# Layout in DRAM of the rounded output weights: one 8 KB row per partition and load

### What is the reference?

```python
x = layernorm(u + butterfly_ssm(u))            # low rank, 2048 -> 64 -> 2048
def bit_linear(x, w, b):
    gamma_w = clip(mean(abs(w)), 1e-5, None)
    w_dq = clip(round(w / gamma_w), -1, 1) * gamma_w   # ternary weights
    x_dq = clip(round(x * 127 / max|x|), -128, 127) / (127 / max|x|)
    return x_dq @ w_dq.T + b
gate = silu(bit_linear(x, gate_w, gate_b))     # 2048 -> 8192
val = bit_linear(x, val_w, val_b)              # 2048 -> 8192
out = layernorm(x + bit_linear(gate * val, out_w, out_b))   # 8192 -> 2048
```

### Which lines change?

`oq_scr` gets another order of its dimensions. Before, a load picked for each partition 8 pieces of 1 KB, one from each of 8 blocks; a store wrote 7 KB in one piece per partition. Now a load reads 8 KB in one piece per partition, and a store writes 7 pieces of 1 KB per partition. Buffers, waits, order of issue and bytes stay.

```diff
-    oq_scr = nc.dram_tensor("oq_scr", [NH // 2, 128, NPR, 1024], FP8,
+    oq_scr = nc.dram_tensor("oq_scr", [NPR, 4, 128, 8, 1024], FP8,
                             kind=scr_kind).ap()
...
             e.dma_start(
-                oq_scr[b].rearrange("p q d -> p (q d)"),
-                oqb[b % 2][:, 0:NPR, :].rearrange("p q d -> p (q d)")
+                oq_scr[:, b // 8, :, b % 8, :].rearrange("q p d -> p q d"),
+                oqb[b % 2][:, 0:NPR, :]
             ).then_inc(st_oq[b % 2], 16)
...
         def load_ow(w):
-            b = w % 4 * 8
             if w >= NOW:
                 e.wait_ge(p_ch, w - NOW + 1)
             if w < 4:
                 for i in range(2):
                     e.wait_ge(st_oq[i], 16 * 4 * (w + 1))
             e.dma_start(owb[w % NOW],
-                        oq_scr[b:b + 8, :, w // 4 % NPR, :]
-                        .rearrange("b p d -> p b d")
+                        oq_scr[w // 4 % NPR, w % 4, :, :, :]
                         ).then_inc(d_ow[w % NOW], 16)
```

### What did one profiled run look like?

The page is one execution under the profiler, slowest core; times in us unless marked ns, Lnnn a source line. Parts: engine busy times, 40 slices in busy tenths (PEclk is TensorE's granted clock), DMA queues, the critical chain, the costliest instruction groups (busy, mean ns, idle before and its releaser), DMA issues.

```text
span 3078.4 us, 33275 instructions; the slowest of 8 cores (3042.2 to 3078.4 us)
## 1 busy us (share of the span) xinstructions
PE 2888.2 (94%) x13004; PEld 1347.0 (44%) x13004; DVE 1442.4 (47%) x1178; ACT 1263.2 (41%) x1126; POOL 72.5 (2%) x20
## 2 busy tenths in 40 slices
PE   7999599998999999999999998999769879989998
PEld 4555344443444444444444443444324334434443
DVE  2443422222344444444588867887554634335101
ACT  3566556666344444444344444554322322122101
POOL 0212200000000000000000000000000000000000
PEclk7677699999999999999999999999889989989999
DMA  6999689999677767767698988995878898697654
GB/s 217 313 311 315 224 290 320 329 333 317 219 247 251 265 242 252 272 238 252 206 319 289 294 274 271 312 303 187 247 233 260 248 309 276 208 284 239 222 188 150
DMA packets 238666, 809.88 MB, mean 263 GB/s; under 512 B 14128, under 2 KB 129136, under 8 KB 166128
## 3 DMA queue, kind: packets, MB, share of 16 engines
q1 hardware_dynamic: 203696, 740.65, 73.1%
q10 hardware_dynamic: 34816, 67.12, 7.2%
HBM read 648.33 MB, written 159.38 MB: 262 GB/s over the span
## 4 chain that ended last, share of the span: by engine, by line
PE 63%; DMA 22%; DVE 5%; DVEq 3%; issue 2%; ACT 2%; SPq 1%; POOL 0%; ACTq 0%; POOLq 0%
PE pA L672 20%; PE pB L672 20%; PE pA L708 9%; PE pB L708 8%; DMA wst<-h_scr 4%; DMA park<-sg_scr 3%; DMA wst<-gw 3%; DMA hb<-vw 2%; DMA sg_scr<-sg 2%; DMA sg_scr<-park 2%; DMA os<-oq_scr 2%; PE pA L591 2%; PE pA L587 2%; DMA os<-vw 2%; PE pB L564 1%
## 5 line engine op out<-in xcount | busy, mean ns | idle before, releaser
L672 PE MATMUL pB<-X,wq 128*128 128x512 bf16 x4096 | 899.2, 380 | 7.5 <-DVE sg L915 6.8
L672 PE MATMUL pA<-X,wq 128*128 128x512 bf16 x4096 | 896.5, 380 | 9.2 <-DVE wq L849 4.8
L672 PEld LDWEIGHTS pB<-X,wq 128*128 128x128 bf16 x4096 | 401.6, 98 | 493.9 <-issue 13.9
L672 PEld LDWEIGHTS pA<-X,wq 128*128 128x128 bf16 x4096 | 401.0, 98 | 494.3 <-issue 13.7
L708 PE MATMUL pB<-os,hq 128*128 128x512 fp8e4 x1216 | 278.6, 390 | 53.8 <-ACT hq L1192 31.7
L1192 ACT ACTIVATE hq<-wst 128x512 f16<-128x512 int32 x256 | 146.8, 621 | 383.4 <-DVE wst L1006 380.1
L708 PE MATMUL pA<-os,hq 128*128 128x512 fp8e4 x1184 | 269.6, 388 | 19.1 <-ACT hq L1192 10.3
L1231 ACT ACTIVATE habs<-hb 128x2048 f32<-128x2048 f32 x63 | 120.2, 1908 | 394.5 <-DVE hmax L890 212.2
L1155 ACT ACTIVATE wst<-wst,cols 128x2048 int32<-128x2048 f32 x128 | 254.0, 1987 | 19.6 <-DVEq L830 17.7
L1006 DVE TENSOR_TENSOR wst<-wst,park 128x1024 int32<-128x1024 f32 x128 | 154.8, 1223 | 206.4 <-DMA wst<-h_scr 205.2
L1168 ACT ACTIVATE os<-os,cols 128x2048 int32<-128x2048 f32 x64 | 128.0, 2002 | 267.1 <-DMA os<-ow 267.1
(11 more groups left out here) (138 smaller groups left out, 1916.5 us busy)
## 6 DMA issues: line engine op xcount, KB each, us to landing
os<-ow SPq DMA_DIRECT2D x128, 1024.0 KB, 9.9
wst<-gw SPq DMA_DIRECT2D x124, 1024.0 KB, 12.9
os<-oq_scr SPq DMA_DIRECT2D x75, 1024.0 KB, 6.9
wst<-vw SPq DMA_DIRECT2D x64, 1024.0 KB, 9.5
h_scr<-hb SPq DMA_DIRECT2D x64, 1024.0 KB, 10.2
wst<-h_scr ACTq DMA_DIRECT2D x128, 512.0 KB, 7.8
owb<-oq_scr SPq DMA_DIRECT2D x37, 1024.0 KB, 7.7
os<-vw SPq DMA_DIRECT2D x32, 1024.0 KB, 17.2
```

Of the source, the lines that this page charges most:

```text
L672: mm = e.matmul(ps[:, n * 512:(n + 1) * 512], wq[j % NWQ][:, k, :], X[:, k, n * 512:(n + 1) * 512], start=(k == 0), stop=(k == NK - 1))
```

### How fast was the old version?

| | |
|---|---|
| time, median of 2 runs | 3069.31 us (3066.69 to 3071.93) |
| the profiled execution | 3079.89 us |
| its span, slowest of 8 cores | 3078.4 us (3042.2 to 3078.4) |
| TensorE matmul busy | 2888.2 us (94%) |
| packets under 2 KB, of all | 129136 of 238666 |
| SyncE's queue (q1), busy share 1600 to 2000 us | 90.5% |
| `os<-oq_scr`, x75, and `owb<-oq_scr`, x37: median to landing | 6.9 and 7.7 us |
| `wst<-h_scr`, x128: median to landing | 7.8 us |

### Did it help?

Run time went up by 5.3%.

The changed kernel takes 3241.83 us (median of 12 runs) beside 3072.78 us for the kernel before in the same comparison (10 runs); the ratio is 1.0533, with a 95% interval of 1.0509 to 1.0557.

What follows compares the result with a forecast made beforehand. In the third stage TensorE was taken to set the pace, 27.6 us per product, with waits for loads besides. The sum was 3069 - 16 (waits won) + 2 (dearer stores) = 3055 us, between 3034 and 3074 in 8 of 10 cases.

Steps and rivals of the forecast that it cites:

- the price of a store: The 32 stores, now 896 rows of 1 KB: 0.3 us more each, 10 us of engine time over 620 us.
- TensorE waits there for no load: In the stage with the 32 stores, DMA engines 90.5% busy: the dearer stores were counted at 0 to 4 us.
- The gain in the third stage: Of 35.4 us of TensorE's waits for oq_scr loads, 12 to 18 us won, and 3 us of its h waits.
- One reading of a row: Around 2517 us, two issues of oq_scr loads spread over 13.8 us, taken as a queue full of small descriptors.
- The named way to the slower side: Third stage: 8 KB weight rows make 2 KB rows of h wait; 44 us of h waits grow a third, 3084 us.

### Why was the prediction wrong?

The kernel became 5.3% slower (3241.83 beside 3072.78 us; ratio 1.0533, 1.0509 to 1.0557), where 3055 us and a range of 3034 to 3074 us were forecast.

**The main cause: each store of rounded weights writes 896 rows of 1 KB, all at the same one of eight 1 KB places within 8 KB of DRAM addresses, and takes near four times as much of the DMA engines.** The new layout puts partitions 8 KB and products 4 MiB apart and selects the place by `b % 8`. Such a store landed after 21.2 us where it had taken 7.2, and the second stage ended 203 us later. With the loads kept as changed and each store writing 7 KB per partition in one piece again, the loss was gone (3059.94 beside 3089.63 us). With rows of 1 KB kept too, but 9 KB from partition to partition and 8 MiB between products, so that the rows of a store cover all eight places, the kernel took 3042.66 us, 0.9% less than before (3071.58 us on the same chip, ratio 0.9912, 0.9890 to 0.9935). With the products' regions 1 KiB further apart (seven places) the third stage began at 2187.02 us, with 4 KiB (two places) at 2246.87, with the change (one place) at 2383.65, before at 2180.66. With the same addresses written in another order, by one issue for each product, it began at 2360.97. These runs show that the set of addresses decides; that it repeats every 8 KB, and not every 16 or 32, they don't show.

**The step that failed: the price of a store.** The prediction carried the ratio of 1 KB and 8 KB rows, measured on loads, over to the stores, 0.3 us more for each. The engines' time for a store rose from about 2.8 to about 10.9 us (worked out from the queue's share and bytes), 8 us more. That ratio was read from loads whose rows, picked 7 KB apart within a block, cover all places; it says what small rows cost and nothing of where they lie. For the size alone it wasn't bad: with rows of 1 KB written 1280 bytes apart the third stage began at 2187.62 us, and with the 7 KB rows of before, beside the new loads, at 2186.05.

**The second step that failed: "TensorE waits there for no load".** True of the kernel before, and no bound on what a dearer store can do. The stage's DMA engines were 90% busy, so there was room for about a tenth more, and 32 stores at 8 us more are 258 us of engine time, more than fits. The wait came through VectorE, by everything that stood behind these stores in the one queue. Stores of h landed late and VectorE waited 132.3 us for their buffers (3.4 before); loads of output weights landed late and it waited 108.8 us for ScalarE, which rounds them (22.0 before); and it waited 87.5 us for loads of parked gates (62.6 before). TensorE waited 167.6 us for VectorE (9.9 before), and restarts at a lower granted clock (0.89 in place of 0.99 from 1520 to 2120 us) cost about 49 us more.

**The gain in the third stage was forecast in the right direction and at less than half its size.** Forecast: 12 to 18 us of the waits for weights and 3 us of those for h. The sum took 16 us of gain, where these terms give 15 to 21, 18 in the middle; that is 2 us and changes nothing. Measured between the two traces: 22.7 us (36.1 to 13.4, with a row of 0.7 us that the forecast left out) and 7.9 us (44.0 to 36.1), and the stage took 855.3 in place of 897.7 us. About 9 us of the rest is time of the matmuls of this stage, 802.4 us before and 793.0 after, with a granted clock of 0.95 before and 0.97 after; that fewer gaps raised the clock is argued and not tried. With the loads alone changed the kernel took 3059.94 us beside 3089.63 (ratio 0.9902, 0.9871 to 0.9933): about 30 us gained, where the forecast counted 16.

**One reading of a row was wrong.** Two issues of weight loads at about 2517 us were taken to spread over 13.8 us because the queue was full. The first took 3.71 us to issue, then SyncE waited for a buffer, and the second took 0.37 us at 2531.01 us: the merged row holds a wait of 9.7 us. The wait was for TensorE to free the buffer. That full queues had a share would fit the longest issue of these loads, 3.7 us before and 1.9 us after, but a smaller one than the row suggested.

**The named way to the slower side was not what happened.** It had large rows of weights hold up the loads of h in the third stage; those waits fell, from 44.0 to 36.1 us.

The Trainium skill, on its page DMA: Bandwidth & Descriptors, under Latency and other measured facts, tells that copies with rows 4 MiB apart in DRAM run at less than half rate and that 4 KiB more restores all of it. It points to the right kind of cause. The runs here part from it on the cure: 4 KiB more between the regions brought back 137 of 203 us, 1 KiB more brought back 197 us, and 8 MiB exactly was harmless as soon as the partitions lay 9 KB apart. The measurement decides for this access. That page of the Trainium skill tells of rows of 16 KiB, each of which covers all eight places, so its loss and the one here need not be the same thing. The reason given on that page of the Trainium skill, channels of the memory that coincide, is called an inference there, and no run here looks inside the memory.

### What carries over to other kernels?

When a layout is turned so that reads become long, write down the addresses of one store on the other side: if it writes rows of 1 KB and all of them agree modulo 8 KB, as here, where such a store took near four times as much of the engines (an estimate), try an odd number of KB as a pitch (here 9 KB in place of 8 KB, or 1 KiB between regions), which kept the long reads. In a queue that is already 90% busy, price a store by what stands behind it, stores that free buffers and loads that feed the engines, and not only by whether TensorE waits for it. Open a merged row of the timeline before reading its length as the time of one thing.

### What did the runs show of the hardware?

- The cost of writing 1 KB rows followed how many of eight 1 KB places in 8 KB a store covers (a modulus of 16 or 32 KB would order these runs the same way): third stage from 2383.65 us with one, 2246.87 with two, 2187.02 with seven, 2187.77 with eight. Order hardly mattered: seven issues of 128 rows to the same addresses gave 2360.97 us.
- Rows of 1 KB as such were cheap to write: with 1280 bytes from one to the next a store landed after 8.6 in place of 7.2 us.
- Loads of 8 KB rows were worth about 1% of this kernel. Of TensorE's waits for weights in the third stage, 29.7 us lay in two stretches (2455 to 2540 and 2715 to 2750 us) where loads of weights, loads of x1 and stores of the output meet in the queue; in the same stretches of the changed kernel, 203 us later, 1.4 us were left.
